# A decoder layer with experts: the end of the attention stage and the end of the kernel planned anew

### What is the reference?

```python
# x: 8 x 512 x 256; 16 heads of 16; 8 experts of width 256, two for each token; shared width 512
x = x + attention(layernorm(x))
x = x + softmax(layernorm(x) @ ctx.T / 16) @ ctx          # cross attention, 64 context rows
h = layernorm(x)
probs = softmax(h @ w_router.T)
expert_weight, expert_idx = top_k(probs, 2)               # weights divided by their sum
inter = square(relu(einsum('ecd,efd->ecf', binned, w1_stack)))   # binned: tokens by expert
moe_out = scatter_add(weight * einsum('ecf,edf->ecd', inter, w2_stack))
x = x + square(relu(h @ ws1.T)) @ ws2.T + moe_out
```

### What does the change do?

- `w1` and its two parts now lie where the Q and K stacks of parity 0 were, which batch 6 is the last to use. It is loaded at the end of batch 6's scores, and ACT and DVE split it between the slots of batch 7. Of `w2` alone the split is left behind batch 7. The first halves of the shared network are also loaded and split earlier.
- The squares of halves 0 to 3 go from POOL to ACT.
- The row numbers of a batch have two buffers, and the counts of landed scatters two semaphores each, so that writing the numbers of batch a waits for the scatters of batch a - 2.
- POOL no longer adds the two expert results at the end of the kernel; DVE adds both. In batch 7 all rows of batch 5 are scattered ahead of its pairs, and the last pairs of batch 4 go out in the first slots.
- `meta_rows` gets its filler pairs in one copy early in the kernel, in place of eight stores of 128 pairs and one larger one late.
- The orders of PE, ACT and DVE behind batch 7 are new.

```diff
         oh = sb("oh", [P, TB, E], BF16)
-        rows_i = sb("rows_i", [P, 2, TB], I32)
+        rows_i = sb("rows_i", [P, 2, 2, TB], I32)
         zero_i = sb("zero_i", [1, E], I32)
...
-        ws1 = [sb(f"ws1_{i}", [P, KD, FS], F32R) for i in range(2)]
+        got = [None] * 2
+        with ExitStack() as results:
+            got[0] = results.enter_context(nc.sbuf_tensor("got0", [P, B // 2, 2, TB, D], F32))
+        w1 = [sb(f"w1_{i}", [P, E, KD, F], F32R) for i in range(2)]
+        hs = [sb(f"hs{i}", [P, 2, NFS, HB], F32R) for i in range(2)]
+        relu_s = sb("relu_s", [P, 2, 2 * HB])
+        sq_s = sb("sq_s", [P, 2, 2 * HB])
         ws2 = [sb(f"ws2_{i}", [P, NFS, D], F32R) for i in range(2)]
-        hs = [sb(f"hs{i}", [P, 2, NFS, HB], F32R) for i in range(2)]
-
         with ExitStack() as results:
-            got = results.enter_context(nc.sbuf_tensor("got", [P, B, 2, TB, D], F32))
-        w1 = [sb(f"w1_{i}", [P, E, KD, F], F32R) for i in range(2)]
+            got[1] = results.enter_context(nc.sbuf_tensor("got1", [P, B // 2, 2, TB, D], F32))
         w2 = [sb(f"w2_{i}", [P, E, KD, F], F32R) for i in range(2)]
 
         wsraw = sb("wsraw", [P, 2, 2 * FS])
         xs3 = sb("xs3", [P, 2, KD, HB])
         xs2 = [sb(f"xs2_{i}", [P, 2, KD, HB], F32R) for i in range(2)]
-        relu_s = sb("relu_s", [P, 2, 2 * HB])
-        sq_s = sb("sq_s", [P, 2, 2 * HB])
+        ws1 = [sb(f"ws1_{i}", [P, KD, FS], F32R) for i in range(2)]
...
         pos_step = sem("pos_step")
-        rows_done = sem("rows_done"); rows_out = sem("rows_out"); meta_out = sem("meta_out")
+        rows_done = sem("rows_done"); pads_in = sem("pads_in")
+        rows_out = [sem(f"rows_out{i}") for i in range(2)]
+        meta_out = [sem(f"meta_out{i}") for i in range(2)]
...
                 scratch_out(2, 0, 3)
+                sp.dma_start(meta_rows.rearrange("(p r) c -> p (r c)", p=P),
+                             pads_d.rearrange("(p r) c -> p (r c)", p=P)).then_inc(pads_in, 16)
...
 
-            batch(7, 1)
+            sp.wait_ge(s_ready, 64 * 7)
+            sp.dma_start(w1[1][:].bitcast(F32), w1_t).then_inc(w1_in, 16)
 
             def half_load(n):
 
@@ -453,24 +459,20 @@
                 sp.dma_start(xs3[:, h], x_turned[b, :, :, h * HB:(h + 1) * HB]
                              ).then_inc(xs3_in[h], 16)
 
-            sp.wait_ge(vmm_done, 2 * B)
             for i in range(2):
                 sp.wait_ge(scr_out[i], 32 * B)
             half_load(0)
             half_load(1)
+            batch(7, 1)
             context_load(B - 1)
-
-            sp.wait_ge(s_ready, 64 * B)
-            sp.dma_start(w1[1][:].bitcast(F32), w1_t).then_inc(w1_in, 16)
+            half_load(2)
+            half_load(3)
+
...
             sp.wait_ge(pv_done, SLOTS * B)
             sp.dma_start(w2[1][:].bitcast(F32), w2_t).then_inc(w2_in, 16)
-            half_load(2)
-            half_load(3)
...
                          zeros[:].unsqueeze(1).to_broadcast([P, E, D])).then_inc(zero_out, 16)
-            sp.dma_start(meta_rows[SPARE:].rearrange("(e p) c -> p e c", p=P),
-                         pads[:, E:2 * E, :]).then_inc(zero_out, 16)
             turned_store(B - 2)
...
                 sp.dma_start(x_rows[bass.ds(row, P), :], zeros[:]).then_inc(zero_out, 16)
-                sp.dma_start(meta_rows[bass.ds(row, P), :], pads[:, e, :]).then_inc(zero_out, 16)
...
-            sp.wait_ge(meta_out, 16 * 2 * TB * B)
+            for i in range(2):
+                sp.wait_ge(meta_out[i], 16 * TB * B)
...
 
-            pe.wait_ge(ws_lo, 2)
             values(B - 1, 1, SLOTS - 1)
+            pe.wait_ge(ws_lo, 1)
...
             in_mid = router(B - 2, in_mid)
+            pe.wait_ge(ws_lo, 2)
             shared_down(0, [0])
...
             in_mid = context_logits(B - 1, in_mid)
+            shared_up(2, 0)
             in_end = count_rows(B - 2, in_end)
-            shared_up(2, 0)
...
-                    act.wait_ge(rows_out, 16 * 2 * TB * a)
+                    act.wait_ge(rows_out[(a - 1) % 2], 16 * 2 * TB * ((a + 1) // 2))
...
-                    if b == B - 1 and s in (8, 9):
-                        shared_weights_hi(s - 8)
-                    if b == B - 1 and s in (14, 15):
-                        shared_hi(s - 14)
+                    if b == B - 1 and s == 1:
+                        shared_weights_hi(0)
+                    if b == B - 1 and s in (5, 6, 7, 8):
+                        weights_hi(0, s - 5)
+                    if b == B - 1 and s in (11, 12):
+                        shared_hi(s - 11)
...
             copy_o(B - 1, NG - 1)
+            shared_weights_hi(1)
             for q in range(2):
                 shared_relu(0, q)
             for k in range(KD):
                 copy_oT(B - 1, k)
-            shared_relu(1, 0)
+            shared_square(0)
+            shared_hi(2)
             row_norm(B - 2, 1)
             shared_hidden_hi(0)
+            shared_relu(1, 0)
+            shared_relu(1, 1)
             for k in range(KD):
...
-            shared_relu(1, 1)
-            shared_hi(2)
+            shared_hi(3)
             row_norm(B - 1, 0)
...
                 copy_front(B - 1, 0, k)
+            shared_square(1)
             shared_hidden_hi(1)
...
             shared_relu(2, 1)
-            shared_hi(3)
-            weights_hi(0, 0)
-            weights_hi(0, 1)
+            shared_square(2)
             shared_hidden_hi(2)
-            shared_relu(3, 0)
+            shared_hi(4)
+            weights_hi(1, 0)
+            weights_hi(1, 1)
             row_norm(B - 1, 1)
...
+            for q in range(2):
+                shared_relu(3, q)
             for k in range(KD):
...
+            shared_square(3)
             shared_hidden_hi(3)
+            shared_hi(5)
             shared_relu(4, 0)
             router_exp(B - 1)
-            weights_hi(0, 2)
-            shared_hi(5)
-            weights_hi(0, 3)
+            weights_hi(1, 2)
+            weights_hi(1, 3)
...
             shared_hidden_hi(5)
-            for i in range(4):
-                weights_hi(1, i)
...
-                if not (isinstance(a, int) and a == 0):
-                    dve.wait_ge(rows_out, 16 * 2 * TB * a)
-                    dve.wait_ge(meta_out, 16 * 2 * TB * a)
+                if a >= 2:
+                    dve.wait_ge(rows_out[a % 2], 16 * 2 * TB * (a // 2))
+                    dve.wait_ge(meta_out[a % 2], 16 * 2 * TB * (a // 2))
                 apart(dve)
-                dve.tensor_copy(rows_i[:], place[:, :, bass.ds(a * TB, TB)]
+                dve.tensor_copy(rows_i[:, a % 2], place[:, :, bass.ds(a * TB, TB)]
                                 ).then_inc(rows_done, 1)
...
-                    if b == B - 1 and s in (9, 10):
-                        shared_weights_lo(s - 9)
-                    if b == B - 1 and s in (14, 15):
-                        shared_lo(s - 14)
+                    if b == B - 1 and s == 9:
+                        shared_weights_lo(0)
+                    if b == B - 1 and s in (10, 11, 12, 13):
+                        weights_lo(0, s - 10)
+                    if b == B - 1 and s in (12, 13):
+                        shared_lo(s - 12)
...
 
             def experts_add(n):
+                b, h = divmod(n, 2)
+                dve.wait_ge(got_in[b], 32)
+                dve.wait_ge(shared_done, n + 1)
+                dve.tensor_tensor(half_tiles(n), got[b // 4][:, b % 4, 0, 2 * h:2 * h + 2, :],
+                                  half_tiles(n), ALU.add).then_inc(add1_done, 1)
                 dve.wait_ge(add1_done, n + 1)
-                dve.wait_ge(shared_done, n + 1)
-                b, h = divmod(n, 2)
-                dve.tensor_tensor(half_tiles(n), got[:, b, 0, 2 * h:2 * h + 2, :], half_tiles(n),
-                                  ALU.add).then_inc(add2_done, 1)
+                dve.tensor_tensor(half_tiles(n), got[b // 4][:, b % 4, 1, 2 * h:2 * h + 2, :],
+                                  half_tiles(n), ALU.add).then_inc(add2_done, 1)
...
             normalise(B - 1, NG - 1)
             finish(row_stats(B - 2, 1))
+            shared_weights_lo(1)
             row_offset(B - 2, 1)
+            shared_lo(2)
             for i in range(2):
                 add_out(B - 1, i)
             finish(row_stats(B - 1, 0))
             shared_hidden_lo(0)
             row_offset(B - 1, 0)
+            shared_lo(3)
             router_logits(B - 2)
-            shared_lo(2)
             finish(route(B - 2))
+            shared_hidden_lo(1)
             context_max(B - 1)
...
-            shared_hidden_lo(1)
             context_invert(B - 1)
...
-            shared_lo(3)
+            shared_hidden_lo(2)
             row_offset(B - 1, 1)
-            shared_hidden_lo(2)
             shared_add(1)
-            weights_lo(0, 0)
-            weights_lo(0, 1)
             shared_lo(4)
+            weights_lo(1, 0)
+            weights_lo(1, 1)
             shared_hidden_lo(3)
```

(112 more changed lines are left out.)

### Where does the old version spend its time?

The page is one execution under the profiler, slowest core; times in us unless marked ns, Lnnn a source line. Parts: engine busy times, 40 slices in busy tenths (PEclk is TensorE's granted clock), DMA queues, the critical chain, the costliest instruction groups (busy, mean ns, idle before and its releaser), DMA issues. The chain is left out here.

```text
span 957.9 us, 17716 instructions
## 1 busy us (share of the span) xinstructions
PE 856.8 (89%) x5232; PEld 516.9 (54%) x5232; DVE 672.5 (70%) x1551; ACT 588.0 (61%) x1251; POOL 346.1 (36%) x341
## 2 busy tenths in 40 slices
PE   4599999999989999999998999998764899999887
PEld 2223335335434444443533543437764899999887
DVE  4678687788778868878777788735664566665575
ACT  3137676676666677667566666684433677776554
POOL 1104211311153254155136115054566345555640
PEclk9679999999999999999999999998986999999999
DMA  3725931124144133123516411019214454543962
GB/s 118 172 47 127 199 101 55 58 76 92 37 143 66 51 109 95 48 93 105 76 53 170 92 48 35 28 57 272 75 51 83 128 152 139 145 140 117 312 200 88
DMA packets 106242, 101.91 MB, mean 106 GB/s; under 512 B 28966, under 2 KB 99878, under 8 KB 105894
## 3 DMA queue, kind: packets, MB, share of 16 engines
q1 hardware_dynamic: 97574, 82.87, 33.5%
q0 software_dynamic: 8576, 17.90, 5.8%
HBM read 59.41 MB, written 40.98 MB: 105 GB/s over the span
## 5 line engine op out<-in xcount | busy, mean ns | idle before, releaser
L1403 DVE TENSOR_REDUCE mneg<-bank 128x1 f32<-128x512 f32 x512 | 335.5, 682 | 111.1 <-PE bank L617 109.2
L1121 ACT ACTIVATE probs<-bank 128x512 f32<-128x512 f32 x512 | 284.1, 601 | 194.4 <-PE bank L672 192.7
L617 PE MATMUL bank<-KS,QS 96*128 96x512 bf16 x512 | 201.9, 396 | 25.8 <-DVE mneg L1403 15.3
L672 PE MATMUL bank<-QS,KS 98*128 98x512 bf16 x512 | 195.1, 384 | 1.7 <-ACT probs L1121 1.4
L685 PE MATMUL bank<-probs,VO 128*32 128x512 f32 x1024 | 136.4, 604 | 6.7 <-ACT o_sb L1067 6.2
L672 PEld LDWEIGHTS bank<-QS,KS 98*128 98x128 bf16 x512 | 50.5, 99 | 137.0 <-ACT probs L1121 73.5
L617 PEld LDWEIGHTS bank<-KS,QS 96*128 96x128 bf16 x512 | 50.1, 98 | 116.0 <-DVE mneg L1403 79.5
L2026 POOL DMA_INDIRECT y_rows<-yt,mt x72 | 69.0, 959 | 77.6 <-ACT yt L1300 77.3
L1952 POOL DMA_INDIRECT x_rows<-xn,rows_i x64 | 67.1, 1049 | 48.4 <-DVE rows_i L1611 29.9
L849 PE MATMUL bank<-ws,hs 128*128 128x256 f32 x384 | 58.5, 317 | 21.2 <-DVE hs L1714 19.8
L1942 POOL TENSOR_TENSOR rstd<-var,minus_half 128x4 f32<-128x4 f32 x16 | 16.4, 1027 | 153.5 <-DVE var L1466 148.0
(11 more groups left out here) (129 smaller groups left out, 1301.2 us busy)
## 6 DMA issues: line engine op xcount, KB each, us to landing
qk_parts<-parts SPq DMA_DIRECT2D x32, 384.0 KB, 2.5
QS<-qk_parts SPq DMA_DIRECT2D x192, 64.0 KB, 3.1
KS<-qk_parts SPq DMA_DIRECT2D x192, 64.0 KB, 3.2
xt<-x_rows SPq DMA_DIRECT2D x72, 128.0 KB, 2.2
got<-y_rows SPq DMA_DIRECT2D x16, 512.0 KB, 8.7
xs<-in_x SPq DMA_DIRECT2D x8, 512.0 KB, 5.7
x_turned<-xrT SPq DMA_DIRECT2D x8, 512.0 KB, 5.2
xs<-x_turned SPq DMA_DIRECT2D x16, 256.0 KB, 3.7
```

Source lines behind the costliest of these rows:

```text
L617: pe.matmul(bank[4 + n % 2][:], QS[par][0:KS_ROWS, m, q * P:(q + 1) * P], KS[par][0:KS_ROWS, m, :], start=True, stop=True).then_inc(mx_rea ...
L672: pe.matmul(bank[n % NSB][:], KS[par][0:KM_ROWS, h, kb * P:(kb + 1) * P], QS[par][0:KM_ROWS, h, :], start=True, stop=True).then_inc(s_read ...
L1121: act.activation(probs[:, s % 2, j, :], bank[(GH * s + j) % NSB][:], ACT.Exp, scale=HD ** -0.5).then_inc(exp_done, 1)
L1403: dve.tensor_reduce(mneg[:, g % 2, m % GH * TB + q:m % GH * TB + q + 1], bank[4 + n % 2][:], AX.X, ALU.max, negate=True).then_inc(max_done, 1)
```

### What were the times without the change?

| | |
|---|---|
| time, median of 3 | 962.2 us (961.1 to 962.48) |
| the profiled execution | 959.68 us, span 957.9 us |
| PE, DVE, ACT, POOL busy | 89%, 70%, 61%, 36% of the span |
| first transpose of an expert tile starts | 737.50 us |
| last expert matmul ends, about | 883.6 us |
| one scatter of 128 rows of `x_rows` on POOL | 1049 ns on average, 64 of them |
| one scatter of 128 pairs of `meta_rows` on POOL | 990 ns on average, 64 of them |

### What happened to the run time?

Change in run time: -1.4%.

The kernel takes 947.52 us in place of 962.21 (medians of four runs each; after 946.99 to 950.34, before 961.1 to 962.48): a ratio of 0.9855, interval 0.9835 to 0.9876. The profiled execution of after has a span of 945.7 us at a mean granted clock of 0.963, that of before 957.9 at 0.962.

The account below looks back on a forecast made before the run. The prediction took a serial chain over POOL and its scatters to set the first expert tile. Gains of 4, 5, 2.5 and 4 us made 15.5, less two costs of 1 us: net 13.5, giving 948.5 us, range 939 to 958.

Parts of the forecast that it names:

- Matmuls that wait for squares in POOL's queue: Behind batch 7: shared network's matmuls idle 3.64 us behind squares queued after scatters; POOL's queue and squares put at 5 us.
- The wait of the last row numbers for batch 6's pairs: Behind batch 7: the last row numbers wait 2.66 us more for batch 6's pairs to land; put at 2.5 us.
- The slow issue beside the filler stores: The sixteen last scatters run beside the filler stores, one issue taking 4.19 us; slow issues put at 4 us.
- Batch 6's rows behind batch 5's scatters: Normalising batch 6's rows waits 4.59 us for batch 5's row scatter, interleaved with its pairs; put at 4 us.
- The room made by splitting half of the weights in batch 7: Splitting half the expert weights in batch 7 makes room on ACT and DVE, so their work shouldn't become the chain's end.
- the eight extra copies and subtractions: In batch 7: eight more large copies and subtractions, put at a cost of 1 us.
- DVE's additions in POOL's place at the end of the kernel: At the end: DVE takes over POOL's additions but is freed of POOL's company; put at a cost of 1 us.
- What the prediction took for the gate: Behind batch 7: the first expert tile, at 737.50 us, set by a serial chain over POOL and its scatters.

### Why was the prediction right?

The forecast was 948.5 us with a gain of 13.5; the kernel took 947.52, a gain of 14.7. The direction and size of the whole were right. Of its four parts one was right, one was counted twice, one had a wrong mechanism, and of one the cause and the size aren't settled. That the sum came so near is in part luck.

**The main cause.** The work behind batch 7 is a serial chain: deviations, normalised rows, router, row numbers on DVE, then sixteen scatters on POOL, eight of rows and eight of pairs, then the tiles. The change makes this chain end 12.2 us earlier: the first load of pairs, which waits for the last scatter, starts at 728.91 us in place of 741.13, and the span of the profiled execution falls by 12.2 us too. Of this, 9.0 us is that the last row numbers are ready earlier (701.67 in place of 710.63 us), and the rest that the scatters behind them are issued in less time. The largest part that was isolated is the move of the squares from POOL to ACT, from both sides: with the squares alone put back on POOL the kernel took 952.77 us, 5.3 more (ratio to the kernel before 0.9942 in place of 0.9855, intervals clear of each other); with them alone moved in the kernel before, it took 955.30, 4.4 less than before on the same chip. The rest of the 14.7 us was not isolated part by part.

**Matmuls that wait for squares in POOL's queue, put at 5 us: right.** Measured 4.4 to 5.3 by medians, some 8 by the ratios to the kernel before. The clock, which the prediction didn't see, has a small part in it: with the idle 4.64 us ahead of them, the 24 matmuls behind the squares took 5.25 us, without it 3.14. But the next 24 of the same form then took 4.64 us in place of 3.12, so that some 0.6 us is left.

**The wait of the last row numbers for batch 6's pairs, put at 2.5 us: counted twice.** The wait was there (2.66 us), and it vanished when the squares alone left POOL, as the pairs then went out earlier. With the waits for batch 6's scatters put back into the kernel after, it cost nothing: the numbers found the scatters landed. The late pairs came of the same squares in POOL's queue, so the two terms don't add. The second buffer and the move of the squares each do away with this wait: where the squares stood on POOL again and the buffers were two, the numbers were written (705.59 us) before the last pairs were issued (705.98), and with one buffer they would have come some 5 us later, an estimate from the 3.75 us that the kernel before took from the end of that issue to the numbers. What the run with the waits put back did bring back is another thing, which is in the diff but not in the prediction: with all eight of batch 6's row scatters, and not six, ahead of batch 7's last deviations, the pairs came 2.5 us later (949.91 us in all, with an interval that overlaps that of the change).

**The slow issue beside the filler stores, put at 4 us: wrong mechanism, size not settled.** With the late filler stores put back into the kernel after, the slow issue was 2.58 us, as without them; with them taken out of the kernel before, and the squares moved, it was still 4.19 us. So the stores don't slow the issue. They delay what lands behind them: the wait for the first row tile went from 2.18 to 9.24 us, the first load of pairs from 728.91 to 731.50, and the time to 951.41 us, some 4 us, with an interval that overlaps. In the kernel before they delayed only the row tiles: its last pairs were issued 12.4 us behind the last such store, not 8.9, and the load of pairs followed 3.1 us later, no later than without stores (3.1 to 4.1). So taking them away there as well as the squares gained nothing over the squares alone (957.06 us, a ratio of 0.9958, against 0.9951). The eight row scatters themselves take 13.55 us from first to last in place of 16.29, and that 2.7 us goes with DVE's order: the issue of 4.19 us is in all three kernels with the old order, the one of 2.57 or 2.58 in all eight with the new (last section).

**Batch 6's rows behind batch 5's scatters, put at 4 us: not settled.** The wait of 4.59 us did go, to 0.78. But with rows and pairs interleaved again in batch 7, only 2.08 us of it came back, and the time was 946.63 us, not more than the change's, so that no run shows this term in the time. The prediction put the delay to the interleaving, which doesn't make it by itself: with interleaving and both the load and the split of `w1` late (948.82 us), the scatter was issued ahead of the loads of weights and nothing waited for it. The traces offer the loads as another cause: with two of them ahead of the last scatter of rows the wait was 4.59 to 5.28 us in three kernels, with one beside its issue 2.08 (interleaving alone put back), with none ahead no wait. No run moved the loads alone.

**The room made by splitting half of the weights in batch 7: not needed.** With `w1` split behind batch 7 again the kernel took 946.80 us, a ratio of 0.9874 with an interval that overlaps the change's. DVE did become the end of the first tile's wait (3.35 us), but the tile started no later, and the pairs set the pace anyway. What the eight extra copies and subtractions cost in batch 7 (put at 1 us) can't be told: batch 7 ended between 647.2 and 649.5 us over all kernels, 2.1 us apart also between kernels with the same batch 7. DVE's additions in POOL's place at the end of the kernel, put at 1 us, cost 1.5 in the two traces; over all kernels that stretch varies by more (72.7 to 74.3 us with POOL's additions, 73.4 to 76.1 without).

**What the prediction took for the gate.** It reckoned by the first tile, which moved 16.3 us. That was too much: the first four tiles run ahead, and the fifth then waited 3.96 us, since its row tile is loaded behind the pairs. The clearest case is the kernel before with the squares on ACT and the filler pairs early: its first tile started 9.2 us earlier than before, its pairs were loaded 3.1 us earlier, and its last expert matmul ended 0.9 us earlier. That a sum of 15.5 us less 2 agreed with the measured gain is in part luck: errors met. It had 2.5 us counted twice, 4 us for rows and 4 us for an issue of which no run shows as much clear of noise, against an order of scatters and new orders of the engines that weren't counted.

**What stays open.** With the squares and the late fillers both put back, the kernel took 953.36 us, a ratio of 0.9912, so that over half of the gain of 14.7 us remained. Two pieces of it can be named: the second buffer, some 5 us of row numbers by the estimate above as long as the squares stand on POOL, and 2 to 4 us for the order of the scatters ahead of the last deviations, with an interval that overlaps. What else remains may lie in the new orders of PE, ACT and DVE and in where the weights' loads fall, which no run shows; the parts overlap, and the kernel before alone took 959.2 to 962.2 us by the medians of its five sets of runs.

### What carries over to other kernels?

Before adding up waits, ask of each whether it would still be there once the wait ahead of it is gone: two waits that end on the same queue are one. Take as the gate of a stage the last of the loads that all its tiles need, not the first tile that starts, and read the wait of a later tile to see whether the first one only ran ahead. When a serial chain over an engine sets the end, move off that engine what another can do, and price the stretch of matmuls behind each idle gap with its clock as well as the gap, and see whether the slow stretch has only moved to later matmuls.

### What did the runs show of the hardware?

**A scatter's issue on POOL can wait for DVE's operations with two SBUF inputs.** A scatter of 128 rows usually takes 0.96 us to issue. Where it starts inside such an operation, it ends 0.81 to 0.85 us after one has ended. DVE's timeline of before, with one scatter of POOL:

```profile
716.32 2.34 DVE L1740 TENSOR_TENSOR w<-w,w 128x1024 fp32r<-128x1024 f32 x2
718.60 1.27 DVE L1714 TENSOR_TENSOR hs<-sq_s,hs 128x512 fp32r<-128x512 f32 x2
...
725.82 4.62 DVE L1740 TENSOR_TENSOR w<-w,w 128x1024 fp32r<-128x1024 f32 x4
726.07 1.80 POOL L1952 DMA_INDIRECT x_rows<-xn,rows_i  x1 [0.30 <-issue]
```

Four such operations stand back to back until 719.87, and the scatter that started at 716.52 took 4.19 us, to 720.71. After, DVE's order has an addition with an input from PSUM between them:

```profile
707.38 2.34 DVE L1754 TENSOR_TENSOR w<-w,w 128x1024 fp32r<-128x1024 f32 x2
...
709.65 0.67 DVE L1737 TENSOR_TENSOR xs<-bank,xs 128x512 f32<-128x512 f32 x1
710.25 1.27 DVE L1725 TENSOR_TENSOR hs<-sq_s,hs 128x512 fp32r<-128x512 f32 x2
```

The scatter of 707.99 took 2.58 us, to 710.57, which is 0.85 after 709.72; the next, of 710.87, took 1.50, to 712.37, which is 0.85 after 711.52. But a row of such operations doesn't always hold a scatter to its end: the four of 725.82 let the scatter of 726.07 in after the first (it ended at 727.87, 0.84 after 727.03), with no input from PSUM between. What decides that is open. This pattern was read from the traces; no run tested it alone. The page "SBUF — State Buffer" of the Trainium skill, section "SBUF: two separate sides", says that DVE and GpSimd share a pair of ports that one of them holds for a whole instruction, and that a DVE operation with two SBUF inputs takes it only against a GpSimd operation that reads SBUF. That GpSimd, locked out, can't write the descriptors of its DMAs it says of DVE operations in a mode with two ports. The trace agrees with the first in that a scatter's issue is held by operations with two SBUF inputs, for 4.19 us in place of 0.96; which port does it, no run here shows.

**An idle gap of PE can be paid for twice.** The same 24 matmuls took 3.14 us without a gap ahead, 5.49 behind a gap of 3.64 us in the kernel before, and 5.25 and 4.63 behind gaps of 4.64 and 4.65 us with the squares put back on POOL (the latter with the late filler stores too). Windows of before at the gap and the matmuls behind it, with the granted clock third from last:

```profile
688.00:692.00 4.00, 0.36 (x4) 0.16 (x3) 3.35 (x4) 2.04 (x4) 2.56 (x3) 0.83 0.10 39
692.00:697.50 5.50, 5.50 (x26) 5.50 (x27) 4.73 (x4) 2.67 (x6) 4.14 (x3) 0.51 0.00 0
```

And of after, where the same matmuls have no gap ahead:

```profile
685.00:688.20 3.20, 3.17 (x25) 2.94 (x24) 1.89 (x4) 1.61 (x4) 2.68 (x4) 1.00 0.17 60
```

In the nearly idle 4 us the clock falls (0.83 on average), the 24 matmuls behind run at 0.51, about the lower of the two levels (1.2 of 2.4 GHz), and from 697.5 it is 1.00 again. The 2.35 us that the matmuls lose is most of another gap. Moving the gap away doesn't win all of that: the next 24 of the same form took 3.11 us before,

```profile
701.38 3.11 PE L849 MATMUL bank<-ws,hs 128*128 128x256 f32 x24
```

and after 4.64, at a clock of 0.64, though PE had idled only 0.67 us directly ahead of them and 0.55 us some 5 us earlier. Both sets together gained 0.8 us (8.60 to 7.78).

**Small stores can delay what lands behind them.** Put back into the kernel after, the late stores of eight-byte pairs, eight of 128 and one larger, added 3 us to the landing of the last pairs (6.6 in place of 3.6 us) and left the slow issue at 2.58 us. There the last pairs were issued 8.9 us behind the last store. In the kernel before, with the same stores, it was 12.4 us, and the pairs had landed after 3.1.
